# The opening of a graph-and-attention kernel: bias spread on GpSimd, first statistics from sums and squares, and the fourth Wv Wo chunk in three rounded passes

### What does this kernel compute?

```python
W  = adj * adj                                   # 256 x 256, the same for every item
x  = layernorm(x + einsum('bnf,nm->bmf', x, W) + bias)          # "mix", then h
z_l, z_g = h @ W_lang.T, h @ W_grav.T
v  = h @ W_V.T
A_l = relu(cosine(z_l)) * not_eye ; A_g = exp(-dist2(z_g) / (2 sigma^2)) * not_eye
K  = w * rows_to_one(A_l) + (1 - w) * rows_to_one(A_g)
x  = layernorm(h + (K @ v) @ W_O.T)
```

### What does the change do?

- Loads: adj goes behind the second Wv Wo chunk. The bias is no longer copied to 128 rows by a DMA; ScalarE's queue loads it as one row, and GpSimd spreads it.
- Warm-ups: 9 in place of 7, on a constant of the framework instead of a tile that VectorE fills.
- First mix: the passes stand in another order (the last tiles' passes between the first tiles' and the closing passes), and the check for a low part of the mix stands inside it.
- Statistics of the first pair: the sum comes with the addition of the bias (an accumulating output), the squares from a Square of ScalarE with the mean as its bias and an accumulating output, in place of bn_stats and bn_aggr. h0 tiles: one by ScalarE, three by VectorE (two and two before).
- The fourth Wv Wo chunk: both operands are cut in high and low parts, and three passes of four products take the place of four f32 products.
- ScalarE's and VectorE's orders up to the first projection are changed to fit.

```diff
-WARM_UPS = 7
+WARM_UPS = 9
...
             load_wvo(0)
+            load_wvo(1)
             sp.dma_start(mask[:], adj.rearrange("(j p) m -> p j m", p=P)).then_inc(adj_loaded, 16)
-            load_wvo(1)
...
-            sp.dma_start(bias_b[:], bias.broadcast_to([P, D])).then_inc(bias_loaded, 16)
...
-            norm_factors(0, 0, 0, 2)
-            norm_factors(0, 1, 2, T)
+            pool.wait_ge(bias_loaded, 16)
+            nc.gpsimd.partition_broadcast(bias_b[:], bias_row).then_inc(bias_spread, 1)
+            for b in range(PAIR):
+                first_factors(b)
             x1_lo(3)
...
+            def first_square(t):
+                act.wait_ge(first_nmean_made, t + 1)
+                nc.scalar.activation(h[0][:, t], mixed[:, t], ACT.Square, bias=first["nmean"][:, t:t + 1],
+                                     accum_out=first["squares"][:, t:t + 1]).then_inc(first_squared, 1)
...
+            act.dma_start(bias_row, bias).then_inc(bias_loaded, 16)
             for t in range(T):
                 act.wait_ge(x0_loaded[t], 16)
                 hi(x_s[0][:, t], x_raw[:, t]).then_inc(x0_hi, 1)
+            act.wait_ge(wvo_loaded[C - 1], 16)
+            hi(w3_s[0][0], wv_raw[:, C - 1]).then_inc(w3_hi, 1)
+            first_square(0)
+            first_square(1)
+            act.wait_ge(wo_last_loaded, 16)
+            hi(w3_s[1][0], wo_raw[:, C - 1]).then_inc(w3_hi, 1)
+            first_square(2)
+            first_square(3)
             act.wait_ge(mix_ready, T)
-            normalize(0, 1, 0, 0, h[0], mixed).then_inc(h0_ready[0], 1)
             x1_hi_of(0)
+            first_normalize(0)
             x1_hi_of(1)
+            save_wvo(0)
+            save_wvo(1)
             x1_hi_of(2)
-            normalize(0, 2, 0, 2, h[0], mixed).then_inc(h0_ready[2], 1)
+            save_wvo(2)
+            save_wvo(3)
+            ht_hi_of(0, 0)
             x1_hi_of(3)
-            for c in range(C):
-                save_wvo(c)
-            ht_his(0)
+            for c in range(1, C):
+                ht_hi_of(0, c)
...
+            def first_mix_sum(t):
+                dve.wait_ge(mix_ready, t + 1)
+                nc.vector.scalar_tensor_tensor(mixed[:, t], bank[MIX[0][t]][:], 1.0, bias_b[:], ALU.mult, ALU.add,
+                                               accum_out=first["total"][:, t:t + 1]).then_inc(mix_out, 1)
+
+            def first_mean(t):
+                dve.wait_ge(mix_out, t + 1)
+                nc.vector.tensor_scalar(first["nmean"][:, t:t + 1], first["total"][:, t:t + 1], -1.0 / D, None,
+                                        ALU.mult).then_inc(first_nmean_made, 1)
...
-            for t in range(T):
-                x0_lo(t)
-            dve.wait_ge(bias_loaded, 16)
-            mix_outs(0, 0)
-            mix_outs(0, 1)
-            h0_of(1, 1)
+            for t in range(J, T):
+                x0_lo(t)
+            dve.wait_ge(bias_spread, 1)
+            for t in range(T):
+                first_mix_sum(t)
+                first_mean(t)
+            dve.wait_ge(w3_hi, 1)
+            lo(w3_s[0][1], wv_raw[:, C - 1], w3_s[0][0]).then_inc(w3_split, 1)
+            h0_of(1)
+            dve.wait_ge(w3_hi, 2)
+            lo(w3_s[1][1], wo_raw[:, C - 1], w3_s[1][0]).then_inc(w3_split, 1)
             x1_lo(0)
+            h0_of(2)
+            h0_of(3)
             x1_lo(1)
-            h0_of(3, 2)
-            x1_lo(2)
             wl_hi_of(0)
             wl_hi_of(1)
             wl_lo_of(0)
             wl_lo_of(1)
+            x1_lo(2)
+            ht_lo(0, 0)
             wl_hi_of(2)
             wl_hi_of(3)
-            for c in range(C):
+            for c in range(1, C):
                 ht_lo(0, c)
...
+            def wvo_last_chunk():
+
+                pe.wait_ge(w3_hi, 2)
+                for c in range(C):
+                    nc.tensor.matmul(bank[WVO[c]][:], w3_s[0][0][:, P * c:P * c + P], w3_s[1][0], start=False, stop=False)
+                pe.wait_ge(w3_split, 1)
+                for c in range(C):
+                    nc.tensor.matmul(bank[WVO[c]][:], w3_s[0][1][:, P * c:P * c + P], w3_s[1][0], start=False, stop=False)
+                pe.wait_ge(w3_split, 2)
+                for c in range(C):
+                    nc.tensor.matmul(bank[WVO[c]][:], w3_s[0][0][:, P * c:P * c + P], w3_s[1][1], start=False,
+                                     stop=True).then_inc(wvo_ready, 1)
...
-            pe.wait_ge(mix_lo_known, 1)
-            mix_has_lo = pe.value_load(mix_lo_sum[0:1, 0:1].bitcast(I32))
-            for b in range(PAIR):
-                mix_batch(0, b, x0_hi, x0_split)
-            for v in range(2, C):
-                for c in range(C):
-                    wvo_chunk(v, c)
+            mix_has_lo = first_mix()
+            for c in range(C):
+                wvo_chunk(2, c)
+            wvo_last_chunk()
```

More of the change, by code:

```diff
@@ L93, in bass_adj_resnorm_kernel, with norm_buffers @@
         d2_scale = scal[:, 7:8]
-        def norm_buffers(name):
-            return {n: sb(f"{name}_{n}", [P, G * T] + s) for n, s in (("stats", [6]), ("mv", [2]), ("veps", []), ("nmean", []),
+        def norm_buffers(name, tiles):
+            return {n: sb(f"{name}_{n}", [P, tiles] + s) for n, s in (("stats", [6]), ("mv", [2]), ("veps", []), ("nmean", []),
                                                                       ("rstd", []), ("nmr", []))}
@@ L102, in bass_adj_resnorm_kernel @@
         last_stats = sb("last_stats", [P, J, 2, 6])
-        ln = [norm_buffers("ln1"), norm_buffers("ln2")]
+        ln = [norm_buffers("ln1", T), norm_buffers("ln2", G * T)]
+        first = {n: sb(f"first_{n}", [P, T]) for n in ("total", "nmean", "squares", "veps", "rstd", "nmr")}
         wl_raw, wv_raw = h[1], y0
@@ L112, in bass_adj_resnorm_kernel @@
         wvo_raw = y0
+        bias_row = row_r[0:1, :]
+        w3_s = [[z[:, 0].rearrange("p b s n -> p (b s n)")[:, D * part:D * part + D] for part in range(2)] for z in (zl_t, zg_t)]
         row_mask = [mix_w, bias_b[:].rearrange("p (j n) -> p j n", j=J)]
@@ L136, in bass_adj_resnorm_kernel @@
         bias_loaded = sem("bias_loaded")
+        bias_spread = sem("bias_spread")
         gates_loaded = sem("gates_loaded")
@@ L151, in bass_adj_resnorm_kernel @@
         mix_lo_known = sem("mix_lo_known")
+        wo_last_loaded = sem("wo_last_loaded")
+        w3_hi = sem("w3_hi")
+        w3_split = sem("w3_split")
         wvo_ready = sem("wvo_ready")
@@ L225, in bass_adj_resnorm_kernel @@
         lns = [norm_sems("ln1"), norm_sems("ln2")]
+        first_nmean_made = sem("first_nmean_made")
+        first_squared = sem("first_squared")
+        first_veps_made = sem("first_veps_made")
+        first_rstd_made = sem("first_rstd_made")
+        first_nmr_made = sem("first_nmr_made")
         def tiles_of(b):
@@ L242, in load_wvo @@
                 sp.dma_start(wv_raw[:, v], w_v_c[:, v]).then_inc(wvo_loaded[v], 16)
-                sp.dma_start(wo_raw[:, v], w_o_c[:, v]).then_inc(wvo_loaded[v], 16)
+                sp.dma_start(wo_raw[:, v], w_o_c[:, v]).then_inc(wo_last_loaded if v == C - 1 else wvo_loaded[v], 16)
             load_wvo(0)
+            load_wvo(1)
             sp.dma_start(mask[:], adj.rearrange("(j p) m -> p j m", p=P)).then_inc(adj_loaded, 16)
-            load_wvo(1)
             for t in range(T):
                 sp.dma_start(x_raw[:, t], x_pairs[0][:, t]).then_inc(x0_loaded[t], 16)
-            sp.dma_start(bias_b[:], bias.broadcast_to([P, D])).then_inc(bias_loaded, 16)
             for v in range(2, C):
@@ L297, in norm_factors, with first_factors @@
                 nc.gpsimd.tensor_tensor(b["nmr"][:, ns], b["nmean"][:, ns], b["rstd"][:, ns], ALU.mult).then_inc(made["nmr_made"], 1)
+            def first_factors(b):
+                ns = tiles_of(b)
+                pool.wait_ge(first_squared, J * b + J)
+                nc.gpsimd.tensor_scalar(first["veps"][:, ns], first["squares"][:, ns], 1.0 / D, LN_EPS, ALU.mult,
+                                        ALU.add).then_inc(first_veps_made, 1)
+                pool.wait_ge(first_veps_made, b + 1)
+                nc.gpsimd.tensor_tensor(first["rstd"][:, ns], first["veps"][:, ns], minus_half[:, 0:J],
+                                        ALU.pow).then_inc(first_rstd_made, 1)
+                pool.wait_ge(first_rstd_made, b + 1)
+                pool.wait_ge(first_nmean_made, J * b + J)
+                nc.gpsimd.tensor_tensor(first["nmr"][:, ns], first["nmean"][:, ns], first["rstd"][:, ns],
+                                        ALU.mult).then_inc(first_nmr_made, 1)
             def lang_norms(k):
@@ L346, in _ @@
                                     pattern=[[P, J], [-1, N]], channel_multiplier=1).then_inc(mask_made, 1)
-            norm_factors(0, 2, T, 2 * T)
+            norm_factors(0, 0, 0, T)
             lang_norms(0)
@@ L367, in normalize, with first_normalize @@
                 act.wait_ge(lns[which]["nmr_made"], done)
-                b, n = ln[which], k * T + t
```

(153 more changed lines are left out.)

### What does the profiler show before the change?

How to read it: one execution, slowest core, us unless ns; L and a number is a source line. 1 busy time by engine, 2 the same in 40 slices (tenths; PEclk the granted TensorE clock), 3 DMA queues, 4 the chain that set the end, 5 groups by cost and what they waited for, 6 DMA issues and landing times.

```text
span 133.1 us, 1688 instructions; the slowest of 8 cores (132.1 to 133.1 us)
## 1 busy us (share of the span) xinstructions
PE 124.5 (93%) x588; PEld 100.2 (75%) x588; DVE 85.3 (64%) x228; ACT 55.5 (42%) x99; POOL 34.1 (26%) x55
## 2 busy tenths in 40 slices
PE   6959999999999999999999999999999999999910
PEld 6614754888888888888898888888888888889900
DVE  0075797899996052675445385237467899989680
ACT  3007007999211932363153431335435443537700
POOL 2000044459998000040081000000004430035330
PEclk9999999999999999999999999999999999999997
DMA  2899999920000000000300000000000000000584
GB/s 105 195 307 266 308 209 312 287 64 0 2 0 0 0 5 0 0 1 2 79 0 0 5 0 0 0 0 0 0 0 2 5 2 0 0 0 0 172 295 168
DMA packets 5465, 9.29 MB, mean 70 GB/s; under 512 B 848, under 2 KB 1104, under 8 KB 5456
## 3 DMA queue, kind: packets, MB, share of 16 engines
q1 hardware_dynamic: 5456, 9.18, 23.6%
HBM read 7.08 MB, written 2.10 MB: 69 GB/s over the span
## 4 chain that ended last, share of the span: by engine, by line
PE 87%; DMA 5%; DVE 2%; SPq 1%; POOLq 0%; POOL 0%; issue 0%
PE bank L843 55%; PE bank L856 8%; PE bank L916 6%; PE bank L862 6%; DMA aff<-w_o_t 5%; PE bank L917 4%; PE bank L939 4%; PE bank L909 2%; PE bank L896 1%; PE bank L890 1%; DVE last_stats L677 1%; SPq L242 1%; DVE mixed L672 1%; POOLq L43 0%; POOL last_rstd L357 0%; DVE mixed L833 0%
## 5 line engine op out<-in xcount | busy, mean ns | idle before, releaser
L856 PE MATMUL bank<-aff,y 128*128 128x512 f32 x32 | 15.1, 614 | 1.5 <-DMA aff<-w_o_t 1.5
L523 DVE SCALAR_TENSOR_TENSOR zg_t<-zg_t,bank 128x512 fp32r<-128x512 f32 x8 | 5.4, 688 | 14.8 <-ACT zg_t L388 14.8
L303 POOL TENSOR_TENSOR r_l<-guarded,minus_half 128x4 f32<-128x4 f32 x2 | 2.0, 1018 | 43.5 <-DVE guarded L605 43.5
L856 PEld LDWEIGHTS bank<-aff,y 128*128 128x128 f32 x32 | 6.0, 197 | 8.4 <-issue 6.0
L520 DVE TENSOR_TENSOR v_lo<-bank,v_hi 128x512 fp32r<-128x512 f32 (+1 forms) x9 | 5.7, 629 | 7.9 <-ACT v_hi L364 7.9
L388 ACT ACTIVATE zl_t<-bank 128x512 fp32r<-128x512 f32 x8 | 4.8, 595 | 13.1 <-PE bank L843 13.1
L364 ACT ACTIVATE v_hi<-bank 128x512 fp32r<-128x512 f32 (+1 forms) x9 | 4.9, 548 | 11.7 <-PE bank L843 11.7
L292 POOL TENSOR_SCALAR ln_veps<-ln_mv 128x2 f32<-128x2 f32 (+2 forms) x6 | 1.7, 276 | 29.7 <-DVE ln_mv L534 29.5
L388 ACT ACTIVATE zg_t<-bank 128x512 fp32r<-128x512 f32 x8 | 4.6, 593 | 10.6 <-PE bank L843 10.6
L369 ACT ACTIVATE h<-mixed,ln_nmr,ln_rstd 128x512 f32<-128x512 f32 x6 | 4.6, 806 | 9.1 <-POOL ln_nmr L297 9.1
L523 DVE SCALAR_TENSOR_TENSOR zl_t<-zl_t,bank 128x512 fp32r<-128x512 f32 x8 | 5.3, 685 | 4.7 <-ACT zl_t L388 4.7
(11 more groups left out here) (157 smaller groups left out, 356.4 us busy)
## 6 DMA issues: line engine op xcount, KB each, us to landing
y<-w_v SPq DMA_DIRECT2D x4, 256.0 KB, 6.7
aff<-w_o_t SPq DMA_DIRECT2D x4, 256.0 KB, 8.5
x_raw<-x SPq DMA_DIRECT2D x4, 256.0 KB, 7.6
h<-w_lang_t SPq DMA_DIRECT2D x2, 512.0 KB, 15.5
x_raw<-w_grav_t SPq DMA_DIRECT2D x2, 512.0 KB, 12.9
out<-y SPq DMA_DIRECT2D x1, 1024.0 KB, 5.1
out<-mixed SPq DMA_DIRECT2D x4, 256.0 KB, 3.5
k_nm<-x SPq DMA_DIRECT2D x1, 512.0 KB, 12.8
```

Source lines behind the costliest of these rows:

```text
L523: return nc.vector.scalar_tensor_tensor(dst, hi_part.bitcast(F32), -2.0, double, ALU.mult, ALU.add)
L856: last = nc.tensor.matmul(bank[WVO[c]][:], wv_raw[:, v, P * c:P * c + P], wo_raw[:, v], start=(v == 0), stop=(v == C - 1))
```

### What were the times without the change?

| | |
|---|---|
| time before, median of 3 runs | 152.42 us (152.23 to 152.55) |
| the profiled execution: its own time | 134.87 us |
| its span on the slowest core (all: 132.1 to 133.1) | 133.1 us |
| TensorE busy | 124.5 us, 93% of the span |
| VectorE, ScalarE, GpSimd busy | 85.3, 55.5, 34.1 us |
| chain that ended last | TensorE 87%, DMA 5%, VectorE 2% |
| granted TensorE clock, mean of the cores | 0.985 to 0.994 |
| the loads bias_b and mask | 256 KB each, 9.4 and 5.8 us from issue to landing |

### Did it help?

Change in run time: -6.1%.

The kernel after took 155.64 us (median of 10 executions, 142.5 to 159.15), the kernel before beside it 152.46 (151.93 to 152.7). The ratio reported with them is 0.9386 (0.9331 to 0.9442, a 95% interval), which reads as 6% faster. It is not: it sets the three shortest executions after (142.50, 143.11, 143.78) against all ten of before. In those three every core had a mean granted TensorE clock of 0.96 or more; in the seven others (153.26 to 159.15) two to six cores had a mean of 0.80 to 0.85. The clocks of the ten executions of before are not on record, but in later ones the kernel before took 151.4 to 152.9 us with two cores at 0.82, and 133.8 to 137.7 with none.

A forecast was written before the change was run, and what follows sets the result against it. The prediction took TensorE to bound the opening. Shorter chunk passes and an earlier first mix were to gain 0.8 to 0.9 us, 0.5 kept after later low parts: 151.9 us, from 151.0 to 153.1.

The forecast's parts named there:

- The way to the other side: Opening: bias spread or ScalarE order comes a microsecond later than counted, second mix and first projection wait; time 153.1 us.
- The chunks end near 23.3 instead of 24.2: TensorE's opening: the Wv Wo chunks were to end near 23.3 us instead of 24.2.
- 0.68 us of rounded passes: Fourth Wv Wo chunk: twelve single-pass products, 2.75 us, replace four products of 3.43 us; 0.68 us less.
- 0.2 us of an earlier end of the first mix: First mix: second chunk lands some 0.9 us sooner with adj behind it, but the mix ends only 0.2 us sooner.
- The last h0 tile at 23.4 instead of 24.25: Before the transposes: four ScalarE squares replace four VectorE statistics, so the last h0 tile is ready at 23.4 us.
- I keep 0.5 us: Up to the second mix: later x rounding and GpSimd low parts give some back; 0.5 of 0.8 to 0.9 us stays.

### Why was the prediction wrong?

The prediction was 151.9 us, from a gain of 0.8 to 0.9 us in TensorE's opening of which 0.5 was to be kept. The measured median is 155.64 us. Like against like the kernel after is slower: 140.9 to 142.7 us against 133.8 to 135.6 on one chip with all cores at the full clock (5.3%), and 153.3 to 159.2 against about 152.5 with two or more cores at a granted clock near 0.81.

- **The step that failed, and the main cause: the bias spread on GpSimd had no price in the sum.** The way to the other side that the prediction called the strongest let the spread come one microsecond late. The instruction does take only 0.8 to 1.3 us. But in the profile after GpSimd was silent for 9.49 us ahead of the spread and 13.06 us behind it. The first silence is hidden: the spread ended at 12.60 us, and VectorE's first instruction that reads the bias began at 16.42, behind a wait for the mix. The second ends at 25.67 us, 6.7 us behind the squares it should have answered at 18.96; VectorE waits for GpSimd, TensorE for VectorE, and TensorE stood still for 5.6 us. With the spread undone alone, the rest of the change kept, the kernel took 135.2 us against 140.9 to 142.7 for the whole change at the full clock; with the spread alone in the kernel before, 142.9 (one execution) against 134.9 to 137.7. That the lateness does it was shown without a spread: about 5 us of added memsets ahead of the first factors cost the kernel before 4.5 us. Over the eight cores of the kernel after the silences are 9.0 to 10.4 us ahead of the spread and 9.9 to 13.1 behind it; what fills them was not shown.
- **The pause costs twice.** TensorE stood still for 5.6 us, and its granted clock was then 0.52 over 5.4 us. So 16 transposes took 3.52 us instead of 1.91, and the last rounded pass ahead of them 2.07 us instead of the 1.08 that it took with the bias by DMA: about 2.6 us of the second mix's 7.2 us of delay are clock, by my estimate from these differences. The transposes start 5.6 us later (29.78 against 24.16) and take 1.6 us more. In this profile they took 2.39 to 3.62 us on seven of the eight cores, and with the bias by DMA, without the pause, 1.91 us on all eight.
- **"The chunks end near 23.3 instead of 24.2", from 0.68 us of rounded passes and 0.2 us of an earlier end of the first mix: the first term was right, the second did not come.** With the bias by DMA it took 6.17 us from the start of the third chunk to that of the transposes (median of the eight cores), against 6.86 before: 0.69 us less. The first mix began 0.7 us sooner (11.90 against 12.57) but took 4.90 us instead of 4.08, as the check for a low part and a wait of 0.3 us for VectorE's low parts of x now stand inside it. It ended at 16.88 us against 16.66, where a second profile of the kernel before has 17.00.
- **"The last h0 tile at 23.4 instead of 24.25": missed.** With the bias by DMA it was ready at 24.26 us, as late as before, since GpSimd's second factors came at 23.22. TensorE had no wait there.
- **"I keep 0.5 us": the mechanism was right, the size wrong.** It was said that ScalarE's later rounding of the last x tile and GpSimd's low parts behind it would give a part back. With the bias by DMA that rounding came 1.8 us later than before, the low parts of W_lang ended 0.6 us later (31.53 against 30.89), and the first projection waited for them. Everything was given back: the ratio to before is 0.9969 (0.9922 to 1.0016), no difference that can be told.
- **The level of the clock was not in the prediction at all.** It took 152.42 us as the time of a kernel whose longest span is 133.1 us, and the 17 us between them only as executions that differ. In later executions of the kernel before, times of 151.4 us and more came with two or more cores at a granted clock near 0.82 and spans of 149 to 152 us, and never without. The reported 0.9386 sets the full clock after against, by these times, the low clock before.

A theory of mine fell on the way: that the pause in TensorE's work lets an execution keep its clock. With no such pause (the bias by DMA) ten executions of ten kept it, and in the kernel before with the spread the clock of core 0 fell before 16 us, and from there to the end of the transposes TensorE had one wait, of 0.31 us.

### What carries over to other kernels?

A GpSimd operation can cost far more than its own time. Over three profiled executions with the bias spread by GpSimd, two of the kernel after and one of the kernel before with the spread added, partition_broadcast took 0.8 to 1.3 us, and GpSimd was silent for 8 to 11 us ahead of it and 10 to 14 us behind it, with no instruction in the profile. Look for such a long "issue" gap on GpSimd around an operation, and keep one that shows it off a kernel whose GpSimd has small steps on the critical path; placing it, with both silences, where nothing is due would be another way, which no run here tried. Work that GpSimd does once in the opening can hold TensorE through VectorE's program order, even where TensorE reads nothing from GpSimd. And set the granted clock and the span of each core beside a time before you read it: one kernel at one level of the clock against another at the other level turned the sign here.

### What did the runs show of the hardware that was not expected?

- The low clock takes cores in pairs (0 and 1, 2 and 3, 4 and 5, 6 and 7), one pair or several, at a mean of 0.80 to 0.85. In 42 of the 46 such executions on record a die has one pair low and the other at 0.96 or more: in one of the kernel before cores 0 and 1 have spans of 149 to 150 us, cores 2 and 3 of 132. So the spans and clocks are to be read core by core.
- How often it comes depends on the kernel. On two chips before was at the low clock in 23 of 38 executions, and the kernel after with the bias by DMA, with the new or the old warm-ups, in 1 of 22. Its median was 135.2 and 135.0 us beside 152.1 and 152.0 of before, though both take the same time at the full clock. With the spread it comes again: the whole change was at the low clock in 7 of 10 and 3 of 7, and the kernel before with the spread in 7 of 8. Which part of the rest of the change keeps the clock (the load order, the first mix, the rounded chunk, the statistics) was not isolated and stays open; the warm-ups are not it.
